# Two of the four chunk loads of x and Wq issued from ScalarE's DMA queue instead of SyncE's

**Profile.** How to read it: one execution, slowest core, us unless ns; L and a number is a source line. 1 busy time by engine, 2 the same in 40 slices (tenths; PEclk the granted TensorE clock), 3 DMA queues, 4 the chain that set the end, 5 groups by cost and what they waited for, 6 DMA issues and landing times.

```text
span 53.4 us, 763 instructions; the slowest of 8 cores (52.4 to 53.4 us)
## 1 busy us (share of the span) xinstructions
PE 49.4 (93%) x272; PEld 42.8 (80%) x272; DVE 36.3 (68%) x59; ACT 28.1 (53%) x51; POOL 17.6 (33%) x18
## 2 busy tenths in 40 slices
PE   4999799988999999999999999999999999999910
PEld 3799488847878888888889988889999999888900
DVE  0300769109998989803999999999920769996830
ACT  4500514077829996007899995925918597400000
POOL 4000000000000000547999384183999079100000
PEclk9999999999999999999999999999999999999999
DMA  0389896999999898999200000000000000002764
GB/s 0 71 313 273 193 279 193 272 320 377 307 328 288 328 301 146 126 317 377 113 0 0 0 0 0 6 0 0 0 0 12 0 0 0 0 0 107 285 243 150
DMA packets 2579, 7.65 MB, mean 143 GB/s; under 512 B 400, under 2 KB 656, under 8 KB 2448
## 3 DMA queue, kind: packets, MB, share of 16 engines
q1 hardware_dynamic: 2576, 7.61, 48.0%
HBM read 6.56 MB, written 1.05 MB: 142 GB/s over the span
## 4 chain that ended last, share of the span: by engine, by line
PE 73%; DMA 18%; ACT 2%; SPq 1%; DVE 1%; issue 1%; DVEq 0%
PE bank L461 19%; DMA xq_raw<-in_xT_Wq_dram 18%; PE bank L470 7%; PE bank L405 7%; PE bank L404 7%; PE bank L406 7%; PE bank L448 5%; PE bank L447 5%; PE bank L444 5%; PE bank L472 4%; PE bank L426 2%; ACT xq_hi L191 2%; PE bank L432 2%; PE bank L429 2%; PE bank L480 2%; SPq L135 1%
## 5 line engine op out<-in xcount | busy, mean ns | idle before, releaser
L282 DVE TENSOR_TENSOR xq_lo<-xq_raw,xq_hi 128x512 fp32r<-128x512 f32 (+2 forms) x14 | 11.6, 859 | 2.7 <-ACT xq_hi L191 2.5
L191 ACT CAST xq_hi<-xq_raw 128x512 fp32r<-128x512 f32 (+2 forms) x14 | 8.1, 619 | 7.9 <-DMA xq_raw<-in_xT_Wq_dram 7.9
L157 POOL TENSOR_TENSOR xq_raw<-xq_raw,ck_raw 128x512 f32<-128x512 f32 x1 | 1.3, 1287 | 20.5 <-DVE xq_raw L317 20.5
L470 PE MATMUL bank<-k_both,q_hi 128*128 128x512 f32 x16 | 5.7, 399 | 0.0
L282 DVE TENSOR_TENSOR ck_lo<-ck_raw,ck_hi 128x1024 fp32r<-128x1024 f32 x4 | 4.8, 1224 | 0.4 <-ACT ck_hi L191 0.4
L191 ACT CAST ck_hi<-ck_raw 128x1024 fp32r<-128x1024 f32 x4 | 4.1, 1050 | 1.2 <-DMA ck_raw<-in_cT_Wk_dram 1.2
L448 PE MATMUL bank<-ck_hi,ck_lo 128*128 128x512 f32 x12 | 4.7, 390 | 0.0
L447 PE MATMUL bank<-ck_lo,ck_hi 128*128 128x512 f32 x12 | 4.7, 390 | 0.0
L472 PE MATMUL bank<-k_both,q_lo 128*128 128x256 f32 x16 | 4.5, 281 | 0.0
L163 POOL TENSOR_TENSOR x_bv<-x_rows,bv_rows 128x512 f32<-128x512 f32 x3 | 4.3, 1438 | 0.0
L426 PE MATMUL bank<-xq_hi 128*128 128x512 f32 x12 | 3.4, 408 | 0.7 <-DVE xq_hi L296 0.4
(11 more groups left out here) (90 smaller groups left out, 132.5 us busy)
## 6 DMA issues: line engine op xcount, KB each, us to landing
xq_raw<-in_xT_Wq_dram SPq DMA_DIRECT2D x4, 512.0 KB, 8.0
ck_raw<-in_cT_Wk_dram SPq DMA_DIRECT2D x4, 512.0 KB, 11.9
wv_raw<-in_Wv_dram SPq DMA_DIRECT2D x1, 1024.0 KB, 18.0
x_rows<-in_x_dram SPq DMA_DIRECT2D x1, 1024.0 KB, 19.7
out_dram<-out_rows SPq DMA_DIRECT2D x3, 256.0 KB, 2.1
bv_rows<-in_bv_dram SPq DMA_DIRECT2D x1, 256.0 KB, 17.7
out_dram<-out_rows SPq DMA_DIRECT2D x2, 128.0 KB, 2.0
bqk_col<-in_bqk_dram SPq DMA_DIRECT2D x1, 4.0 KB, 9.8
```

The lines of the kernel that those rows point to most:

```text
L191: nc.scalar.copy(hi, raw).then_inc(done, 1)
L282: nc.vector.tensor_tensor(lo, raw, hi.bitcast(F32), ALU.subtract).then_inc(done, 1)
L470: nc.tensor.matmul(s_bank[k][:, :], q_hi[:, c, cols(k)], k_both[:, :, c, keys], start=c == 0, stop=False, skip_group_check=True)
```

**Timings so far.**

| | before |
|---|---|
| median of 3 runs | 55.75 us (54.63 to 56.41) |
| the profiled execution's own time | 55.0 us |
| its span, slowest core (core 6) | 53.4 us |
| spans of the 8 cores | 52.4 to 53.4 us |
| granted clock of the cores | 0.995 to 1.000 |
| TensorE busy (share of the span) | 49.4 us (93%) |
| DVE / ACT / GpSimd busy | 36.3 / 28.1 / 17.6 us |
| HBM read / written | 6.56 / 1.05 MB |
| median issue to landing of an x/Wq chunk | 8.0 us |

**Computes.**

```python
Q = jnp.einsum('bqd,de->bqe', x, Wq) + bq          # x, ctx: (16, 256, 512) f32; W: (512, 512)
K = jnp.einsum('bkd,de->bke', ctx, Wk) + bk
V = jnp.einsum('bkd,de->bke', ctx, Wv) + bv
attn = jax.nn.softmax(jnp.einsum('bqe,bke->bqk', Q, K), axis=-1)
return jnp.einsum('bqk,bke->bqe', attn, V) + x
```

**Modification.** SP issues only chunks 0 and 2 of x/Wq, and then its other loads as before. ACT waits until DVE has made the random bits, issues chunks 1 and 3 on its own queue, and goes on to the hi copies. The semaphores, the buffers, the bytes and all the arithmetic are the same.

```diff
         def sync_program(sp):
-            for c in range(DC):
+            for c in (0, 2):
                 sp.dma_start(xq_raw[:, c, :], xT_Wq[c]).then_inc(xq_loaded[c], 16)
             sp.dma_start(bqk_col[:, :, :], bqk).then_inc(bqk_loaded, 16)
             for c in range(DC):
...
             def biased_hi_of(hi, raw, which, k, done):
                 nc.scalar.activation(hi, raw, ACT.Identity, bias=bqk_col[:, which, k:k + 1]).then_inc(done, 1)
+
+
+            act.wait_ge(bits_done, 1)
+            for c in (1, 3):
+                act.dma_start(xq_raw[:, c, :], xT_Wq[c]).then_inc(xq_loaded[c], 16)
 
             for c, first, last in xq_act:
                 act.wait_ge(xq_loaded[c], 16)
```

**After the run.** Change in run time: +6.8%.

| | before | after |
|---|---|---|
| median of all runs | 55.86 us (54.63 to 56.41) | 60.56 us (58.25 to 63.23) |
| ratio, from part of the runs (below) | | 1.068, 95% interval 1.055 to 1.080 |
| the profiled execution's own time | 55.0 us | 58.3 us |
| its span, slowest core | 53.4 us (core 6) | 57.0 us (core 4) |
| spans of the 8 cores | 52.4 to 53.4 us | 53.8 to 57.0 us |

In three of the seven executions after the change two or four cores of a die ran at a mean clock near 0.85, as cores of the kernel before also did once on another chip (61.96 us); the ratio leaves these three out and sets the other four (58.25 to 58.92 us) against the two quickest of before (54.63 and 54.86 us), while against the mean of all six of before, 55.67 us, the same four are 5.0% slower.

What follows compares the result with a forecast made beforehand. The prediction took TensorE to bound the kernel from chunk 0's landing on: +0.9 us for a later chunk 0 and -0.3 us before chunk 2 give +0.6 us on 55.75 us, so 56.35 us, range 55.1 to 57.8 us.

Steps and rivals of the forecast that it cites:

- a later chunk 0: At the first x/Wq loads: chunk 0 lands 0.35 to 1.4 us later, taken as 0.9 us, and moves the end.
- TensorE bounds the kernel, and the landing of chunk 0 moves the end: From chunk 0's landing on, TensorE was to bound the kernel, starting at 6.12 us and idling once more, 0.33 us.
- Fewer issues on SP gain nothing, and a second queue brings no more bytes: Loads are held by transfer, engines 95% busy at 285 GB/s; two issues fewer, about 0.5 us each, bring no more bytes.
- The two queues are served alike, so the rest of chunk 0 shares with chunk 1 and chunk 0 lands 0.9 us later: At the first loads, 0.1 to 0.4 MB shared with chunk 1 delays chunk 0 by 0.35 to 1.4 us, taken as 0.9.
- The sharing forecast: The rest of chunk 0 shares the engines with chunk 1, so chunk 0 lands 0.9 us later.
- Chunk 1 lands soon after chunk 0, chunks 2 and 3 when they did: In the x/Wq loads, chunk 1 follows chunk 0 closely, chunks 2 and 3 keep their times; 0.33 us idle goes.
- The granted clock stays at 1.00: TensorE idles near a microsecond between the warm-ups' end at 5.75 us and chunk 0, yet its clock stays at 1.00.
- -0.3 us for chunk 2: TensorE's idle time of 0.33 us before chunk 2 goes away, counted as -0.3 us.

**Why the prediction was wrong.**

The prediction was +0.6 us, within 2% of before. The kernel became 6.8% slower. The direction was right, but by luck: the term that made the forecast slower, a later chunk 0, did not appear. The reason and the size were wrong.

**The main cause.** Chunk 1 of x and Wq lost its place. SP issues chunk 2 at 1.18 us, ACT issues chunk 1 at 1.48 us, and the DMA engines moved nearly all of chunk 2 first: in the profiled execution no packet of ACT's queue moved before 4.8 us on any core. Chunk 1 landed at 8.7 to 10.3 us instead of 6.6 to 8.3 us, and TensorE, which had run from chunk 0 to chunk 1 without a gap, sat idle for 2.02 us on the slowest core. Three runs bear this out. With chunk 2 held back until chunk 0 was there, ACT's queue moved from 3.3 to 3.6 us and chunk 1 landed at 7.2 to 8.4 us. With chunks 0 and 1 both from SP, chunk 1 landed at 6.6 to 8.2 us. And with no second queue at all, the order 0, 2, 1, 3 made the kernel 2.6% slower (1.9 to 3.3%) in two executions, chunk 1 landing at 8.4 to 9.7 us, and 6 and 8% slower in two more, in which single cores had a mean clock of 0.97. With chunk 1 back in time the kernel was still 4.3 and 3.6% slower than before, as the wait moved to chunk 2 or chunk 3 and the end stayed long. These three ran on a chip on which the change itself was not run, so they show when chunk 1 lands and not what share of the 6.8% that is.

**Step by step.**

- *TensorE bounds the kernel, and the landing of chunk 0 moves the end.* Right, but only half of what had to be asked. Chunk 1 had little in hand: it landed at 7.85 us and its matmuls began at 8.95 us, with casts of about half a microsecond between. Chunk 1 landing 2.1 us later could not be hidden.
- *Fewer issues on SP gain nothing, and a second queue brings no more bytes.* Right: the slowest core moved 0.74 MB from 1 to 5 us, where the slowest core of before moved 0.78 MB. The Trainium skill says the same in "Trainium Kernel Development and Optimization", Key Constraints: loads issued from several engines run on the same 16 DMA engines, and only the sequencers' issue time is saved.
- *The two queues are served alike, so the rest of chunk 0 shares with chunk 1 and chunk 0 lands 0.9 us later.* This step failed. Chunk 0 landed at 4.4 to 5.6 us over the cores, where it had landed at 4.3 to 5.9 us before. Nothing of chunk 1 moved beside it. The sharing forecast is real where the issues coincide: with ACT's wait for the random bits taken away, both first chunks were issued at 0.74 us, the queues moved 0.38 and 0.32 MB from 2 to 5 us, chunk 0 landed at up to 7.8 us, and the kernel took 61.38 us beside 56.76 us. The Trainium skill ("DMA: Bandwidth & Descriptors", Queues, rings and completion order) says that a DMA engine goes round the queues that it has work for, a packet of some 9 to 17 descriptors at a time. Up to 5 us the trace of the change does not show such turns (0.74 MB of SP's queue against none), although both queues had loads issued; from 7 to 9 us it does, with 135 packets of SP's queue against 147 of ACT's.
- *Chunk 1 lands soon after chunk 0, chunks 2 and 3 when they did.* Failed, and it is the step that costs most. Chunk 1 came 5 us after chunk 0 and behind chunk 2, at 9.92 us on the slowest core; chunk 3, second in ACT's queue, came at 11.7 to 14.1 us and not at 10.7 to 12.4 us.
- *The granted clock stays at 1.00.* Failed on two of eight cores, and those two are the slowest (57.0 and 56.6 us; the others 53.8 to 55.7 us). They had been without work for 2.0 and 2.2 us, and 0.6 and 0.2 us after they had gone to work again the clock fell to 0.50, that is 1.2 GHz, until shortly before chunk 2; chunk 1's matmuls took 4.42 us on the slowest core and not 2.88 us. "TensorE: Matmul & The Clock Gate" in the Trainium skill, Part 1, has half rate as the state after idleness. On one chip, 8 more matmuls on random numbers ahead of chunk 1's left no core with a mean clock below 0.986 in four executions, where five of six without them had a core at 0.970 or less; the ratio went from 1.062 to 1.048, with overlapping intervals, and the median from 57.95 to 57.57 us.
- *The end of the kernel was not looked at.* From the start of DVE's last output row to the end of the span took 1.03 us more on the slowest core (3.41 against 2.38 us), and 0.58 us more in the mean of the eight cores (3.14 against 2.56 us). In the run with one queue it was 2.54 us.

**What adds up.** Between the slowest cores of the two profiles: -0.70 us since chunk 0 happened to come earlier on this core, +2.18 us of waiting for chunk 1, +1.54 us for its matmuls at the lower clock, -0.33 us for a wait before chunk 2 that is gone, -0.12 us in the rest, +1.03 us at the end: +3.6 us. Taken over all eight cores, where no single core's luck counts, the mean span grew by 2.55 us (52.75 to 55.3): 1.5 us of waiting for chunk 1, 0.4 us at the lower clock (two cores of eight) and 0.6 us at the end. The prediction had -0.3 us for chunk 2 right, on the one core that waited there before, and none of the three large terms.

**What can make chunk 1 later still.** While it moves, it shares the engines with the load that SP issued next. With the small bias load (4 KB) ahead of the context chunks, as in the change, chunk 1 landed at 8.5 to 9.5 us on one chip. The two queues take turns packet by packet while chunk 1 moves, and the bias packets of 32 bytes take little of the engines' time: from 7 to 9 us, in the first profile of the change, SP's queue moved 0.04 MB in 135 packets beside 0.55 MB in 147 of ACT's. With the biases behind them, so that a 512 KB context chunk stood beside it, it landed at 9.2 to 11.2 us on the same chip, and the kernel took 60.58 us instead of 58.48 us.

**What stays open.** Why the engines take the two queues so nearly in the order of issue, when a difference of 0.3 us decides it, was not shown. Nor was it shown why the change costs 6.8 and 6.2% on two chips and 2.7% on a third; on the third TensorE waited only 0.6 to 1.2 us for chunk 1 and no core's clock fell there.

**What to carry to other kernels.**

When loads are split over two queues, write down the order in which all of them are issued, in time and not by queue, and ask of each one when its consumer needs it. The first load is not the only critical one: a stage that runs without gaps has a deadline for every chunk, and one chunk moved behind another costs the gap and then, on some cores, a slower clock after it. A second queue moved no more bytes here, where the DMA engines were already 95% busy.

**What the runs showed of the hardware beyond that.**

**A small fetch among the last stores.** In the kernel before and in the one-queue kernel, no packet of the instruction queue (q14) falls among the last stores. In all nine profiles with loads from ACT's queue (the change included, three times) one packet of 8 KB does, on every core. The queues of the slowest core before, from 50.5 us to the end, and after, from 53.5 us to the end:

```profile
q1 hardware_dynamic: 459, 0.55, 54.4%
```

```profile
q1 hardware_dynamic: 432, 0.52, 43.3%
q14 instruction: 1, 0.01, 2.0%
```

That packet took 0.4 to 1.2 us on the cores of the changed kernel, and the cores where it took longest have the longest ends: 0.40 us of packet and 2.73 us from the last output row on core 1, 1.15 us and 3.49 us on core 3. The mean end over the cores was 2.9 to 3.6 us in those nine profiles, against 2.5 to 2.6 us in the two without. That the packet holds up the stores behind it on its DMA engine fits this and was not tested by itself, nor was what it fetches. "DMA: Bandwidth & Descriptors" in the Trainium skill, Queues, rings and completion order, has row 14 as the runtime's own, for refills among others.

**A fall of the clock is not certain.** Core 7 of the changed kernel sat idle for 2.23 us before chunk 1 and ran it at full rate (its first four matmuls in 1.17 us), while core 4 sat idle for 2.02 us and fell to 0.50. The idle time alone does not tell which core will be the slow one.
